# Second layer's attention: the products with the values in runs of two key tiles, and a head group's last two behind the next group's third score unit

## The edit

The products with the values are issued for two key tiles in a row: key tiles 0 and 1 behind unit 6 of their group, 2 and 3 behind unit 10, 4 and 5 behind unit 14, and 6 and 7 behind unit 2 of the next group (in the last group, at its end). The copy of a group's sum moves from behind the next group's first exponential to behind its fourth, its transposes (`y_turn`) and the normalising from behind unit 3 to behind unit 5. Sizes, buffers and the order of the `m` and `x` units stay.

```diff
--- before.py
+++ after.py
@@ -1134,9 +1134,16 @@
             M_BEFORE = [2, 1, 2, 1, 2, 1, 2, 1, 2, 1, 1, 0, 0, 0, 0, 0]
             assert sum(M_BEFORE) == MU and len(M_BEFORE) == XT
             m_before = lambda n: range(sum(M_BEFORE[:n]), sum(M_BEFORE[:n + 1]))
-            AV_LAG = 4
-            av_before = lambda n: [(n - AV_LAG) // 2] if n >= AV_LAG and n % 2 == 0 else []
-            Y_TURN_AT, Y_COPY_AT, NM_AT = 3, 0, 11
+            AV_FIRST = 6
+            Y_TURN_AT, Y_COPY_AT, NM_AT = 5, 3, 11
+
+            def av_after(z, n):
+
+                if n == AV_FIRST - 4:
+                    return [(z - 1, TPB - 2), (z - 1, TPB - 1)] if z else []
+                first = (n - AV_FIRST) // 2
+                return [(z, first), (z, first + 1)] if n >= AV_FIRST and (n - AV_FIRST) % 4 == 0 else []
+            assert sum((av_after(z, n) for z in range(QUADS) for n in range(XT)), []) == [(z, kt) for z in range(QUADS) for kt in range(TPB)][:-2]
 
 
             tasks = ["T", ("K", 0), ("K", 1), "Q", "V"] + [("up", f) for f in range(0, FC, 2)] + [("m", 0, u) for u in range(MU)]
@@ -1391,14 +1398,14 @@
 
                                 ring_freed(pe, "V")
                         score(z, n)
-                        for kt in av_before(n):
-                            attend(z, kt)
+                        for quad, kt in av_after(z, n):
+                            attend(quad, kt)
                         if n == Y_TURN_AT and z:
                             y_turn(z - 1)
                         if n == NM_AT and z + 1 < QUADS:
                             nm_transpose(z + 1)
-                    for kt in range(sum(len(av_before(n)) for n in range(XT)), TPB):
-                        attend(z, kt)
+                for kt in (TPB - 2, TPB - 1):
+                    attend(QUADS - 1, kt)
                 y_turn(QUADS - 1)
 
                 misc_read(pe, ("y", QUADS - 1))
```

## The program it belongs to

```python
xn = _layernorm(x, axis=-1)
x = x + _L1_attn_ref(xn, ...) + _L1_ffn_ref(xn, ...)

# inside _L1_attn_ref
scores = jnp.einsum('bhqd,bhkd->bhqk', q, k) / np.sqrt(HEAD_DIM)
bias = jnp.transpose(rel_bias[bucket_ids], (2, 0, 1))
attn = jax.nn.softmax(scores + bias[None], axis=-1)
out = jnp.einsum('bhqk,bhkd->bhqd', attn, v)
```

## Baseline

| | |
|---|---|
| time, median of 3 (lowest to highest) | 617.36 us (616.23 to 618.76) |
| span of the profiled execution, slowest core | 617.7 us |
| spans of the eight cores | 611.4 to 617.7 us |
| TensorE busy in the span | 488.7 us (79%) |
| VectorE, ScalarE, GpSimd busy | 341.0, 308.4, 93.6 us |
| from 515 to 535 us: TensorE, VectorE, ScalarE busy, granted clock | 18.92, 10.58, 11.23 us, 1.00 |
| from 535 to 555 us | 19.34, 11.46, 11.77 us, 1.00 |
| from 555 to 575 us | 19.49, 14.73, 8.29 us, 1.00 |
| from 575 to 595 us | 19.14, 5.79, 13.68 us, 1.00 |
| products with the values (L1363), 32 of them | 34.1 us busy |
| exponentials (L1450), 64 | 63.9 us busy, 1026 ns each |
| row maxima (L1499), 64 | 75.1 us busy, 1221 ns each |

### Profiler output for the unedited kernel

The page is one execution under the profiler, slowest core; times in us unless marked ns, Lnnn a source line. Parts: engine busy times, 40 slices in busy tenths (PEclk is TensorE's granted clock), DMA queues, the critical chain, the costliest instruction groups (busy, mean ns, idle before and its releaser), DMA issues. The chain is left out here.

```text
span 617.7 us, 9203 instructions; the slowest of 8 cores (611.4 to 617.7 us)
## 1 busy us (share of the span) xinstructions
PE 488.7 (79%) x3629; PEld 328.7 (53%) x3629; DVE 341.0 (55%) x522; ACT 308.4 (50%) x617; POOL 93.6 (15%) x100
## 2 busy tenths in 40 slices
PE   2799889999989999999999994300005999999996
PEld 1457766867767778778778772200002543535342
DVE  3469568577486686767686735100004884847500
ACT  1567567666566676675766642300000045464664
POOL 1015343016044110303011116000000000000000
PEclk9869899999989999999999996855555699999999
DMA  8502004002011020020110772030149400000000
GB/s 215 122 12 70 1 7 97 11 2 70 0 25 46 1 69 2 1 70 1 42 28 3 153 166 34 24 62 25 37 142 142 61 1 2 1 1 2 2 1 17
DMA packets 26820, 27.30 MB, mean 44 GB/s; under 512 B 11050, under 2 KB 21202, under 8 KB 26650
## 3 DMA queue, kind: packets, MB, share of 16 engines
q1 hardware_dynamic: 26682, 26.62, 19.8%
q10 hardware_dynamic: 96, 0.10, 0.1%
HBM read 15.52 MB, written 2.76 MB: 30 GB/s over the span
## 5 line engine op out<-in xcount | busy, mean ns | idle before, releaser
L1450 ACT ACTIVATE pT<-slot 128x1024 f32<-128x1024 f32 x64 | 63.9, 1026 | 148.8 <-PE slot L1352 140.9
L1499 DVE TENSOR_REDUCE nm_half<-slot 128x2 f32<-128x1024 f32 x64 | 75.1, 1221 | 106.9 <-PE slot L1332 103.0
L598 PE MATMUL slot<-k_st,q_st 128*128 128x512 f32 (+3 forms) x384 | 110.2, 407 | 4.7 <-DMA k_st<-k_st 4.1
L767 ACT ACTIVATE prob<-slot,negmax 128x1024 f32<-128x1024 f32 (+7 forms) x128 | 94.2, 742 | 19.1 <-DVE negmax L926 12.8
L1327 PE MATMUL slot<-ks_all,qs_all 64*128 64x512 f32 x128 | 35.4, 560 | 79.5 <-DMA qs_all<-q_rows 78.7
L924 DVE TENSOR_REDUCE negmax<-slot 128x1 f32<-128x1024 f32 (+3 forms) x64 | 65.4, 1022 | 50.1 <-PE slot L600 49.5
L614 PE MATMUL slot<-ident,prob 128*128 128x128 f32 x576 | 84.5, 282 | 8.5 <-ACT xqT L803 3.2
L779 ACT ACTIVATE probT<-slot 128x512 f32<-128x512 f32 (+2 forms) x112 | 59.1, 544 | 61.9 <-PE slot L614 61.5
L598 PEld LDWEIGHTS slot<-k_st,q_st 128*128 128x128 f32 x384 | 65.3, 198 | 28.5 <-issue 19.7
L631 PE MATMUL yspace<-probT,v_sb 128*64 128x128 f32 x1152 | 77.6, 280 | 2.4 <-DVE y_sb L952 2.4
L614 PEld LDWEIGHTS slot<-ident,prob 128*128 128x128 f32 x576 | 64.3, 145 | 15.5 <-ACT r_sb L818 5.0
(11 more groups left out here) (211 smaller groups left out, 613.8 us busy)
## 6 DMA issues: line engine op xcount, KB each, us to landing
k_st<-k_st SPq DMA_DIRECT2D x32, 256.0 KB, 4.0
band<-x_vals SPq DMA_DIRECT2D x1, 2048.0 KB, 18.5
band<-x_vals SPq DMA_DIRECT2D x1, 1792.0 KB, 23.0
ks_all<-k_rows SPq DMA_DIRECT2D x4, 384.0 KB, 11.5
ks_all<-zero_row SPq DMA_DIRECT2D x2, 736.0 KB
wkv_all<-in_L_attn_w_kv_up_dram SPq DMA_DIRECT2D x1, 1024.0 KB, 10.7
k_rows<-k_out SPq DMA_DIRECT2D x2, 512.0 KB, 13.8
qs_all<-zero_row SPq DMA_DIRECT2D x2, 384.0 KB
```

Of the source, the lines that this page charges most:

```text
L598: nc.tensor.matmul(ps[:, base + o:base + o + m], q_st[it % 2][a][:, i * P:(i + 1) * P], k_st[it % 2][a][r][:, o:o + m], start=(r == 0), st ...
L767: op = nc.scalar.activation(prob_at(k)[:, a, 0:w], at_slot(task)[:, base:base + w], ACT.Exp, bias=negmax[:, pos, a:a + 1], accum_out=sums[ ...
L1450: freeing(nc.scalar.activation(pT[hp][kt % PT_DEEP][:, :, :], ring(("x", z, n))[:, :].rearrange("p (j t) -> p j t", t=BANK), ACT.Exp), ("x ...
L1499: freeing(nc.vector.tensor_reduce(nm_half[:, h, :, p * QT + i], ring(("m", z, u))[:, :].rearrange("p (a t) -> p a t", t=BANK), AX.X, ALU.m ...
```

## Measured

New time over old: 1.0087, so slower.

| | before | after |
|---|---|---|
| time, median | 617.81 us | 623.92 us |
| ratio, 95% interval | | 1.0087 [1.0057, 1.0117] |
| span of the profiled execution | 617.7 us | 622.1 us |
| TensorE busy | 488.7 us | 493.0 us |
| products with the values | 34.1 us busy, 604 ns a record | 33.9 us busy, 649 ns a record |

The kernel became slower by 0.87%, where no change clear of noise was forecast. With two more runs of the kernel before, its median is 617.81 us instead of 617.36. The last row holds no more than the stage that the change touches, and it is used from here on: before, it is the same on all eight cores to 0.1 us; after, it is longer on every core and no longer the same. A group is numbered 0 to 3.

A forecast was written before the change was run, and what follows sets the result against it. TensorE was taken as the bound in the last 120 us. Savings of 3.8 us at best, less 2.0 for slot waits and 0.9 for maxima, left 0.9 us gained: 617.36 to 616.4 us, within 613.8 to 619.3 us.

The forecast's parts named there:

- Joined products are cheaper: Twelve new pairs of products with the values: second product 0.85 us instead of 1.00, saving 1.8 us in all.
- The wait at the group's end: At three group ends the last product's 0.21 us wait for an exponential was to go, saving 0.6 us.
- Unit 14 waits for a slot: Unit 14 of every group, unit 10 of the last: 0.6 us slot waits, 3.0 us less 1.0 already there, 2.0 net.
- The pair behind unit 6 costs no waiting: Behind unit 6 of each group: the sum held no charge for waiting there.
- The product taken from behind unit 8: Its old place gave VectorE time for maxima; losing it was charged 0.3 us in three groups, 0.9 us together.
- a change of kind: TensorE switching between kinds of product, about 0.18 us each; eight fewer at units 8 and 12 were to save 1.4 us.
- The route to a slower kernel that the prediction named: VectorE bounds units 7 to 10, joins give nothing where ScalarE bounds: about 619.5 us; slower by over 0.5% got 0.13.

## Afterwards

### Why the prediction was wrong

Forecast were 616.4 us and a change of less than 0.5%; measured were 623.92 us, 0.87% slower than before.

What cost the time is one product. In the kernel before, the product with the values for key tile 2 stood between score units 8 and 9, and while it ran VectorE could work off its row maxima. The change moved it behind unit 10. Between units 7 and 11 TensorE then waited more for maxima (7.08 us became 7.59 us at full clock), and behind that stretch the granted clock fell to half, 1.2 GHz, for some 3 us in 13 of 24 places (the first three of four groups, eight cores), at 1.0 to 1.7 us each. With only key tiles 2 and 3 put back behind units 8 and 10, and all the rest of the change kept, the kernel took 618.34 us instead of 623.92 (1.0006 of before), the stage (a core's first score unit with the keys on the partitions to the end of its last product with the values) took 115.5 us instead of 118.6 to 122.1 and 115.3 before, and no place fell. The rest of the change comes out even: with the last two products moved and all others single the stage took 114.3 us, so the move gains 1.1 us, and the pairs behind units 6 and 14 cost 1.2.

Point by point:

- *Joined products are cheaper, about 0.85 us for the second of a pair, and twelve pairs save 1.8 us.* The price is right: a pair took 1.85 us against 2 x 1.00. The saving is not: in the first three groups no pair shortened the stretch in which it stands, as the waits that the missing single product left took more than the 0.15 us. The Trainium skill, "TensorEngine Tiling (Array Packing)", Key Properties, says that a change of tiling mode drains TensorE; the trace agrees as far as it goes, with 0.15 us saved where one product on four column groups follows another, but that the 0.15 us is a drain is not shown.
- *The wait at the group's end goes when the last two products stand behind the next group's third unit.* Right, and this is worth more than the 0.6 us that it was given: done alone it shortened the stage from 115.3 to 114.3 us.
- *Unit 14 waits for a slot, about 0.4 us more than before, and unit 10 of the last group.* Right in kind and size for the first three groups: unit 14 started 0.98 us behind unit 12, where two units at 0.24 us are due, a wait of 0.5 us, and units 11 to 15 took 4.49 instead of 4.31 us. The last group was undersized: its units 7 to 11 and 11 to 15 took 0.38 and 0.59 us longer, some 0.7 and 0.9 us of waiting once the joins are counted. Together that is about 3.1 us where 2.0 net were forecast.
- *The pair behind unit 6 costs no waiting.* Wrong, though small: nothing was charged for the product that it takes from behind unit 4. With the last two products moved in both kernels, units 3 to 7 took 10.33 us with the pair and 10.11 with single products in groups 1 and 2 (9.99 and 9.78 in group 0), 0.2 us longer where 0.15 was to be saved. In the last group, which has no maxima, they took 6.53 instead of 7.36 us.
- *The product taken from behind unit 8 costs 0.3 us a group in VectorE's time.* This is the step that failed first. At full clock units 7 to 11 took 7.59 us instead of 7.08, 0.51 us longer, although by the forecast's own prices 0.15 us for the join and 0.18 us for a change of kind were saved there. So TensorE waited about 0.8 us more for maxima in each of three groups, not 0.3: 2.5 us instead of 0.9. The forecast read TensorE as the bound because it was busy 19 of 20 us. But in these units VectorE was the bound: before, it stood idle 0.25 us between four maxima, and in the changed kernel it ran four without a break in 4.62 us (below). So work taken off TensorE there turned into waiting: with that product moved and no new pair formed, units 7 to 11 shortened by 0.35 us, not by 1.00. The route to a slower kernel that the prediction named, VectorE as the bound in units 7 to 10, was this one. It gave 619.5 us, about what the 1.8 us lost at full clock would have made; that the two are so near is in part luck, as it counted neither the slot waits as they came nor the clock.
- *The clock.* It did not enter the sum at all; the table of before had it at 1.00 in every window of the stage, and that was taken for granted. This missing term is the larger part of the loss. On the slowest core (5) the stage grew from 115.4 to 120.5 us: 1.8 us at full clock (117.2 us, by adding the group times of cores without a fall) and two falls of 1.6 us. Cores 1 and 4 had three falls and 121.4 and 122.1 us.

Timeline of VectorE around units 8 to 10 of group 1, in the kernel before (core 7, two lines) and in the changed kernel (core 5, the last line), there just ahead of a fall:

```profile
543.53 2.36 DVE L1499 TENSOR_REDUCE nm_half<-slot 128x2 f32<-128x1024 f32 x2 [0.34 <-PE slot L1332]
546.14 2.36 DVE L1499 TENSOR_REDUCE nm_half<-slot 128x2 f32<-128x1024 f32 x2 [0.25 <-PE slot L1332]
...
544.07 4.62 DVE L1506 TENSOR_REDUCE nm_half<-slot 128x2 f32<-128x1024 f32 x4 [0.34 <-PE slot L1339]
```

Is it the gap or the pair that brings the clock down? Two runs say the gap. With key tile 2's product moved behind unit 10, key tile 3's behind unit 11 and no new pair formed, 12 of 24 places fell and the kernel took 625.68 us (1.0095 of before). With the pairs kept and the maxima taken over half of the keys (and the exponentials' argument a 64th), which removes these waits, none of 16 places in groups 1 and 2 fell. The new place of the last two products has no part in it: with the pairs and those two left at the group's end, 13 of 24 fell; with those two moved and all others single, none. The waits in question are short, 0.31 to 0.45 us each, with TensorE busy 2.44 of 3.60 us in the changed kernel; in the kernel before it was busy 2.94 of 3.60 us in the same place and never fell in 24. The Trainium skill, "TensorE: Matmul & The Clock Gate", section "A second HAM failure mode: psum-queue depth-cycling", describes a kernel whose short idle spells between groups of matmuls, while it cycles through PSUM, made the clock gate swing between its two levels. The trace agrees in what it shows: here too units cycle through PSUM slots with short waits, and the two levels seen are 0.50 and 1.00.

What is not settled: why one place falls and its twin doesn't. On core 5 the same waits stand in groups 1 and 2, to 0.01 us, and only group 1 fell. No run here varied when a place comes. The runs with halved maxima also met a low clock of 17 to 27 us around the start of group 0, on each core on which TensorE had just waited 1.7 us or more for a transfer; why it lasted so much longer than the other falls is open, and so is what brings it. It spoils their totals, so they bear on groups 1 to 3 only.

### What to carry to other kernels

Work that stands between two units of a three-slot ring can be what lets the reader of the slots catch up; before joining it with its like, look for the wait that stands behind its old place, and take the engine that runs unbroken there as the bound, not the one with the higher busy share over 20 us. Joining saved 0.15 us a pair on TensorE here, but lost more than that in waits in each of the first three groups, and the one product taken from behind unit 8 cost 0.5 us at full clock and up to 1.7 us more by the clock. A granted clock of 1.00 over the whole stage before the change did not hold once its thinnest stretch was made thinner.

### What the hardware showed that was not expected

- Three waits of 0.3 to 0.45 us within 3.6 us were enough for a fall to half clock in about half of the places (13, 13 and 12 of 24 in three kernels). One wait of 0.66 us with a 1.0 us product ahead of it gave none in 24, in three kernels.
- Such a fall is short: the clock was back at 1.00 in the window behind it, and the cost was 1.0 to 1.7 us.
- Cheaper maxima made the kernel slower: with 0.69 instead of 1.22 us per maximum (and the change not made) TensorE was through with the first group's `m` units early, waited 1.7 to 4.8 us for a transfer on seven of eight cores, and held the half clock for 17 to 21 us on those; the kernel took 619.60 us, 1.0031 of before. With the change the half clock lasted 24 to 27 us. The core that waited 0.2 us kept the full clock. That the wait brings the low clock is likely from these 16 cores, but no run varied it alone.
